# Splitting the first pair's columns in the attention tail, and moving a residual behind the gate tiles

**Profile.** One profiled execution on the slowest core, in us unless ns is written; L12 is line 12 of the kernel. 1 busy time (PEld: TensorE's weight loads), 2 busy tenths in 40 slices (PEclk: granted clock), 3 DMA queues, 4 the chain that ended last, 5 costly groups with the idle time before them and its releaser, 6 DMA issues.

```text
span 1636.2 us, 26350 instructions
## 1 busy us (share of the span) xinstructions
PE 1437.3 (88%) x9842; PEld 1075.0 (66%) x9849; DVE 1073.6 (66%) x2358; ACT 755.9 (46%) x1264; POOL 116.6 (7%) x168
## 2 busy tenths in 40 slices
PE   7999999878887995799888999999997889999557
PEld 5666666557783443477786878787773677788446
DVE  4455675778877874688856464555548988886344
ACT  2212211257773665476662222222224877788323
POOL 1000000000000000111000000000010011001323
PEclk9999999999998997899989999999998999999779
DMA  9462201320000000000009910000100000000166
GB/s 328 166 201 78 78 2 76 143 68 14 13 3 1 1 1 1 24 14 5 10 2 297 284 28 1 1 1 0 33 7 7 1 7 2 7 28 27 41 183 182
DMA packets 60285, 96.62 MB, mean 59 GB/s; under 512 B 11091, under 2 KB 48972, under 8 KB 59982
## 3 DMA queue, kind: packets, MB, share of 16 engines
q1 hardware_dynamic: 57742, 78.50, 15.0%
q10 hardware_dynamic: 544, 12.16, 2.2%
q0 software_dynamic: 1872, 4.27, 0.7%
HBM read 73.21 MB, written 37.30 MB: 68 GB/s over the span
## 4 chain that ended last, share of the span: by engine, by line
PE 52%; issue 18%; DVE 15%; ACT 6%; DVEq 4%; DMA 2%; SPq 1%; POOL 1%; ACTq 1%; POOLq 1%
PE bank L1995 9%; PE bank L1996 9%; PE bank L1687 7%; PE bank L1665 7%; DVE MB L919 3%; PE bank L1792 3%; DVE plo L937 2%; PE bank L1843 2%; PE bank L1593 1%; PE bank L1796 1%; PE bank L1797 1%; PE bank L1763 1%; DMA jx<-copy_routed 1%; PE bank L1765 1%; PE bank L1725 1%
## 5 line engine op out<-in xcount | busy, mean ns | idle before, releaser
L937 DVE TENSOR_TENSOR plo<-e,phi 120x512 f16<-120x512 f32 x256 | 180.2, 709 | 51.4 <-ACT phi L1417 47.7
L1411 ACT ACTIVATE e<-bank 120x512 f32<-120x512 f32 x256 | 150.6, 588 | 41.0 <-PE bank L1797 31.8
L1417 ACT ACTIVATE phi<-e 120x512 f16<-120x512 f32 x256 | 161.2, 630 | 8.8
L919 DVE TENSOR_REDUCE MB<-bank 128x4 bf16<-128x480 f32 x256 | 155.8, 648 | 13.5 <-PE bank L1765 10.3
L1342 ACT ACTIVATE act<-bank,bin 127x512 f32<-127x512 f32 x64 | 43.1, 687 | 167.2 <-DVE dec L757 163.2
L1665 PE MATMUL bank<-xT,winT 128*127 128x512 f32 (+1 forms) x256 | 114.6, 593 | 1.3 <-ACTq L1313 1.3
L1687 PE MATMUL bank<-woutT,msk 128*128 128x256 f32 (+1 forms) x512 | 115.2, 379 | 0.0
L676 DVE TENSOR_SCALAR high<-raw 128x512 int32<-128x512 int32 x96 | 41.0, 427 | 111.8 <-ACT raw L1546 60.8
L1687 PEld LDWEIGHTS bank<-woutT,msk 128*128 128x128 f32 (+1 forms) x512 | 96.9, 190 | 15.4
L556 POOL TENSOR_TENSOR veps<-mv,ceps 128x4 f32<-128x4 f32 x32 | 8.9, 278 | 1342.6 <-DVEq L647 1210.8
L1995 PE MATMUL bank<-hah,h1w 128*128 128x512 f32 x256 | 101.3, 396 | 3.6 <-DVE hal L679 3.6
(11 more groups left out here) (308 smaller groups left out, 3520.9 us busy)
## 6 DMA issues: line engine op xcount, KB each, us to landing
copy_routed<-zeros SPq DMA_DIRECT2D x1, 17028.0 KB
jw<-copy_experts SPq DMA_DIRECT2D x23, 385.0 KB, 3.4
seen<-in_h1T SPq DMA_DIRECT2D x8, 512.0 KB, 7.4
seen<-in_h2T SPq DMA_DIRECT2D x8, 512.0 KB, 4.9
h1w<-copy_h1T SPq DMA_DIRECT2D x1, 4096.0 KB, 17.0
h2w<-copy_h2T SPq DMA_DIRECT2D x1, 4096.0 KB, 15.1
ctxp<-in_ctxT SPq DMA_DIRECT2D x13, 240.0 KB, 3.0
jx<-copy_routed SPq DMA_DIRECT2D x23, 132.0 KB, 3.5
```

The source lines that it names most:

```text
L919: dve.tensor_reduce(MB[:, t, h0 // 8, SK + h0 % 8:SK + h0 % 8 + 4], b[:, 0:4 * SK].rearrange("p (h k) -> p h k", h=4), AX.X, ALU.max).then ...
L937: dve.tensor_tensor(plo[:, g % 3, :], e32[:, g % 3, :], phi[:, g % 3, :], ALU.subtract).then_inc(s.lo, 1)
L1411: act.activation(e32[:, g % 3, :], bank[2 + g % 3][0:SK, :], ACT.Exp).then_inc(s.exp, 1)
L1417: act.activation(phi[:, g % 3, :], e32[:, g % 3, :], ACT.Copy).then_inc(s.phi, 1)
```

**Old kernel.**

- time, median of 3 runs: 1639.69 us (1639.01 to 1641.97)
- the profiled execution's own time: 1637.88 us
- its span in the profile: 1636.2 us
- TensorE matmul busy: 1437.3 us (88%)
- VectorE busy: 1073.6 us (66%)
- ScalarE busy: 755.9 us (46%)
- the gated stage, by its first gate product and its last residual: 866.88 to 1217.2 us

**Task.**

```python
def _L2_ffn_ref(x, w1_w, w1_s, w2_w, w2_s, h1_w, h1_s, h2_w, h2_s, w3_w, w3_s):
    D_IN, D_HID = (256, 1024)
    def _tlin(x, w, s):
        return jnp.einsum('bsi,oi->bso', x, w) * s
    h = jax.nn.silu(_tlin(x, w1_w, w1_s)) * _tlin(x, w2_w, w2_s)
    h = jax.nn.gelu(_tlin(h, h1_w, h1_s), approximate=False)
    h = jax.nn.gelu(_tlin(h, h2_w, h2_s), approximate=False)
    return _tlin(h, w3_w, w3_s)
...
x = x + _L2_xattn_ref(_layernorm(x, axis=-1), ctx_1024, ctx_1024, mask_Bx1xSxS2_ik1, ...)
x = x + _L2_ffn_ref(_layernorm(x, axis=-1), L2_ffn_w1_w, L2_ffn_w1_s, ...)
x = x + _L3_xattn_ref(_layernorm(x, axis=-1), ctx_1024, ctx_1024, ...)
```

**Change tried.** The split of the first pair's columns is moved. It was the first thing VectorE did in the gated stage, behind the last residual of the attention. Now it stands in the attention's tail, ahead of the first of its two last residuals, with a wait for the last pair's scores. In the gated stage the residual of the pair before is moved from behind the third gate tile to behind the eighth, and TensorE's wait for it from ahead of the first hidden product to ahead of the transposes that use the same banks. No arithmetic is changed.

```diff
@@ -833,6 +833,14 @@
             dve.drain()
             dve.tensor_copy(placei[:, c], placef[:, c]).then_inc(Hf.place, 1)
 
+        def split_inputs(n):
+            dve.drain()
+            dve.wait_ge(xT_ready, n)
+            for k in range(K2):
+                if k:
+                    dve.drain()
+                split(xhi[:, k, :], xlo[:, k, :], xT[:, k, :]).then_inc(Ff.xs, 1)
+
         def attention(L):
             s, HG, dh, ph, n = X[L.name], L.hg, L.dh, L.phase, L.units
             K, Q = Kpad[L.name], Q2[L.name]
@@ -1027,6 +1035,9 @@
                     divide(sg)
                 if ahead and u == L.split:
                     split_values(i + 1)
+                if L is L2X and i == PAIRS and u == L.projected[0]:
+                    dve.wait_ge(s.sc, L.u0 + PAIRS * n)
+                    split_inputs(4 * 5 + 1)
                 if L is not L1X and before and u in L.projected:
                     projected(i - 1, L.projected.index(u))
                 if 1 <= i + 2 <= PAIRS and u == L.stated:
@@ -1188,21 +1199,12 @@
 
         if phases > 5:
 
-            def split_inputs(n):
-                dve.drain()
-                dve.wait_ge(xT_ready, n)
-                for k in range(K2):
-                    if k:
-                        dve.drain()
-                    split(xhi[:, k, :], xlo[:, k, :], xT[:, k, :]).then_inc(Ff.xs, 1)
-
             def down_residual(i):
                 for h in range(2):
                     dve.wait_ge(Ff.out, i * 2 + (h + 1))
                     residual(i, h, bank[6 + h][:, :])
                 dve.drain().then_inc(res_done, 1)
 
-            split_inputs(4 * 5 + 1)
             for i in range(PAIRS):
                 for t in range(HT):
                     dve.wait_ge(Ff.silu, i * HT + (t + 1))
@@ -1211,8 +1213,8 @@
                                              op1=ALU.mult).then_inc(Ff.m0, 1)
                     dve.drain()
                     split(hah[:, t, :], hal[t][:], raw[:, t % 2, :]).then_inc(Ff.h0, 1)
-                    if t == 2 and i >= 1:
-                        down_residual(i - 1)
+                if i >= 1:
+                    down_residual(i - 1)
                 norm_stats(5, i)
                 norm_rows(5, i)
                 for t in range(HT):
@@ -2006,7 +2008,6 @@
                 last.then_inc(Ff.gate, 1)
                 if t == 1 and i >= 1:
                     turn_down(i - 1)
-            pe.wait_ge(res_done, i + (4 * 5 + 1))
             for t in range(HT):
                 if t == 2:
                     pe.wait_ge(Ff.m0, i * HT + HT)
@@ -2059,6 +2060,7 @@
                 for i in range(PAIRS):
                     pe.wait_ge(Ff.xs, i * K2 + K2)
                     gates_and_first(i, short)
+                    pe.wait_ge(res_done, i + (4 * 5 + 1))
                     transpose_rows(i + (4 * 5 + 2))
                     pe.wait_ge(ld_h2, 16)
                     second(i, short)
```

**Estimate beforehand.** One boundary, where TensorE idles 4.03 us for VectorE's split, and one recurring step, VectorE pacing the gate tiles, were taken to set the time: 1639.7 - 2.5 - 4.2 = 1633.0 us, range 1629.5 to 1636.5.

**Outcome.** Run time stayed within half a per cent, down by 0.45%.

The changed kernel took 1632.83 us in the median of 18 runs (1630.60 to 1642.25), the kernel before 1640.05 us in as many (1637.21 to 1646.84). The ratio is 0.9955, with a 95% interval of 0.9945 to 0.9966. The forecast was 1633.0 us.

A forecast was written before the change was run, and what follows sets the result against it.

The forecast's parts named there:

- the 6.7 of the sum: Whole kernel: 2.5 us gained at the boundary into the gated stage plus 4.2 us in its gate tiles, taken from 1639.7.
- The split of the first pair's columns leaves the path: Boundary between third attention and gated stage: the 3.2 us split fits VectorE's earlier 6.95 us idle; TensorE had idled 4.03 us.
- The branch takes 1.5 us of idle, so 2.5 us are gained: Same boundary: TensorE's value load and branch, unpriced, were taken as 1.5 us of idle; gain 2.5 us, at most 4.0.
- The first gate tile still runs at half clock: Start of the gated stage: clock stays 0.50 in the first gate tile; an earlier rise would add 1 to 1.5 us.
- The residual behind the eighth gate tile saves 1.4 us in each of three pairs, 4.2 us: Gate tiles, paced by VectorE: the previous pair's residual costs TensorE 1.4 us; later it delays only the norm and next splits.
- The delayed splits of the hidden product have slack: After the first hidden product: splits come 1.4 us later each pair, but TensorE is three tiles from needing that output.
- the way to a slower kernel: Hidden product's delayed splits reach TensorE, losing the 4.2 us; with full branch idle and longer half clock 1640.7 us; slower 0.03.

**Why the prediction was right, and which of its steps were not.**

The main cause of the 7.2 us (1640.05 to 1632.83) is what was forecast: two pieces of VectorE work left the path that TensorE waits for, and the two gains add. The split of the first pair's columns, done earlier, took 3.05 us of idle off the start of the gated stage, and 1.46 us came with it from the clock; the three residuals, done later, gave 4.33 us. With the early split alone the kernel took 1637.05 us beside 1640.03, with both parts 1633.78 us on the same chip.

That the total met the forecast of 1633.0 us is in part luck. The stage gained 2.1 us more than the 6.7 of the sum, and about as much was lost in places for which the sum had no term.

- **The split of the first pair's columns leaves the path.** Right. It ran from 851.81 to 854.95 us, in a wait of VectorE's that had been 6.95 us, and TensorE's idle ahead of the gates fell from 4.03 to 0.99 us.
- **The branch takes 1.5 us of idle, so 2.5 us are gained.** Right in kind, mis-sized: 0.99 us was left in this trace, and from the last projection to the first gate product the gain was 3.05 us. The Trainium skill ("Advanced Engine Details and Errata", section "Control Flow Timing") puts one compare-and-branch at about 108 ns; this kernel's load of the value and its branches show only together, as the 0.99 us.
- **The first gate tile still runs at half clock.** Wrong, and worth 1.46 us. The forecast carried the half clock of the trace before over to the changed kernel, and only allowed that an earlier rise would add 1 to 1.5 us. The half clock hung on TensorE's idle, which the change removes: with the split left late, and seven products with no use run in TensorE's wait, the granted clock was 1.00 through the first gate tile, and the time from the first of the attention's last residuals to VectorE's first gate operation shrank from 12.90 to 11.44 us. The Trainium skill ("TensorE: Matmul & The Clock Gate", section "What's actually happening") says that "the default state is throttled, and activity releases the throttle"; by that rule, these traces agree (0.50 behind 4.03 us of idle, 1.00 behind 0.99 us).
- **The residual behind the eighth gate tile saves 1.4 us in each of three pairs, 4.2 us.** Right. The stall of 1.56 us is gone, and the stage from its first gate operation to its last residual went from 344.70 to 340.37 us, 4.33 us. In the trace of the kernel with only the residual moved the second and third pair shortened by 1.41 and 1.39 us.
- **The delayed splits of the hidden product have slack.** Right: the interval of ScalarE's wait at its third tile stayed at 3.01 us, so the way to a slower kernel did not open.
- **The sum has no term for what comes after the stage.** This was the second miss. The stage gained 8.84 us in the two traces, 2.1 more than the 6.7 of the sum; of this 0.24 us is a later arrival and 1.60 us is lost behind the stage. The total fell on the forecast because the gains that were left out or sized too small, the clock's above all, and the later loss nearly cancel.

Where the later loss sits can be read from the next attention. At the stage's last residual the changed kernel was 8.60 us ahead (1215.93 - 1207.33), at the first exponential of that attention 7.50. The first block is the kernel before, the second the changed kernel: the start of that exponential, then two stretches at the same distance from the last residual, in which the last number but two is the granted clock:

```profile
1266.37 0.60 ACT L1411 ACTIVATE e<-bank 120x512 f32<-120x512 f32 x1
...
1254.00:1258.00 4.00, 2.32 (x10) 1.95 (x10) 3.30 (x5) 2.67 (x5) 1.81 (x2) 0.73 0.00 0
1258.00:1262.00 4.00, 4.00 (x18) 3.56 (x17) 2.09 (x5) 0.79 (x3) 0.71 (x1) 0.84 0.00 0
```

```profile
1258.87 0.60 ACT L1413 ACTIVATE e<-bank 120x512 f32<-120x512 f32 x1
...
1245.40:1249.40 4.00, 2.32 (x10) 1.78 (x9) 3.30 (x5) 2.67 (x5) 1.67 (x3) 0.55 0.00 0
1249.40:1253.40 4.00, 4.00 (x13) 3.45 (x13) 2.33 (x5) 0.00 (x0) 0.95 (x1) 0.60 0.00 0
```

These stretches ran at a clock of 0.55 and 0.60 instead of 0.73 and 0.84. From the stage's last residual to the first entry of the last part's job table (`counts`), some 340 us on through code that is the same in every kernel, eight traces show the times below. "Products" are products with no use that TensorE ran in its wait for the split, in the kernel before:

| kernel | last residual to job table, us |
|---|---|
| before | 341.44 |
| before, with twelve products | 340.82 |
| before, with seven products | 342.86 |
| changed, two traces | 343.37, 343.14 |
| only the split moved, two traces | 342.15, 343.01 |
| only the residual moved | 344.32 |

One trace by itself can't tell a loss that the change brings from one that an execution happens to have: the kernel with seven products is that of before from the gates on, and its trace shows 1.4 us more too. But the other executions speak for the change. The mean of the granted clock over whole executions was 0.9529 in 46 of the kernel before and 0.9530 in 12 with the twelve products; it was 0.9510 in 24 of the changed kernel, 0.9513 in 24 with only the split moved and 0.9502 in 11 with only the residual moved. By an estimate from the trace of the kernel before, 7 us less of work at full clock would lower this mean by only 0.0002. And in each of five comparisons the medians of the whole kernel gained 1.1 to 2.8 us less than the stage did in the traces (8.84 us in the stage for 7.2, for example). So most likely a part of the gain is regularly given back behind the stage, with a lower clock. Why moved work should bring a lower clock there stays open; no run here shows it.

**What to carry to other kernels.**

When an engine waits at a stage's boundary for something whose inputs have long been ready, put it into an earlier wait of the engine that makes it, and price the clock too: 3.05 us of idle removed gave 4.51 us here, because the products behind it no longer began at half clock. Where one engine sets the pace tile by tile, work on it that nobody waits for belongs behind the last tile that another engine does wait for; each residual moved gave its full 1.4 us. For gains of a few tenths of a per cent, measure the stretch itself in the trace and the whole kernel in many executions: the stretch shows where the gain is, and only the whole kernel shows what is given back elsewhere (8.84 us gained in the stage, 7.2 in the kernel).

**What the runs showed of the hardware that was not expected.**

- TensorE's granted clock at the start of the stage hung on its idle ahead of it: it was 0.50 behind 4.03 us of idle, 1.00 behind 0.99 us, and 1.00 where seven products with no use filled the wait. In the kernel before the clock had risen to 1.00 (864 to 866 us) while TensorE idled, and fell again as the gates began.
- The length of the stretch at half clock differed between two traces whose code was the same up to there: the gates came to full clock 3.4 us after their first product in the kernel before and 6.1 us after it in the kernel with only the residual moved, where the first pair took 0.7 us more.
- Where the trace names nothing that held TensorE up between the last projection and the gates (a value load and the branches stand there in the code), its idle was 0.99, 0.88, 0.73 and 0.63 us in four traces.
- The whole kernel's mean granted clock was lower with work moved in the stage than without: 0.9510 in 24 executions of the changed kernel, 0.9529 in 46 of the kernel before.
